# Layer 1 attention with the values stationary on TensorE, probabilities divided before their transposes, and expert chunks sent as two transfers

**Profile.** One profiled execution on the slowest core, in us unless ns is written; L12 is line 12 of the kernel. 1 busy time (PEld: TensorE's weight loads), 2 busy tenths in 40 slices (PEclk: granted clock), 3 DMA queues, 4 the chain that ended last, 5 costly groups with the idle time before them and its releaser, 6 DMA issues. The chain is left out here.

```text
span 228.4 us, 4632 instructions; the slowest of 8 cores (225.9 to 228.4 us)
## 1 busy us (share of the span) xinstructions
PE 213.2 (93%) x1547; PEld 194.2 (85%) x1547; DVE 142.7 (62%) x428; ACT 151.0 (66%) x363; POOL 157.6 (69%) x225
## 2 busy tenths in 40 slices
PE   6799989999999999999998998889999999998992
PEld 2589879998999999999994886779899899997991
DVE  2667757777646364554746598994887777463233
ACT  6578695769588595759485625679729769658311
POOL 8047489499919979816989875679968899932800
PEclk9999999999999999999999999979999999999799
DMA  5989949314187867452039650500532014410000
GB/s 127 290 242 297 329 182 299 119 56 155 52 254 232 316 193 279 136 202 95 0 98 270 246 197 0 197 0 3 189 120 85 0 41 158 149 50 0 0 3 23
DMA packets 6831, 32.46 MB, mean 142 GB/s; under 512 B 1159, under 2 KB 1816, under 8 KB 5016
## 3 DMA queue, kind: packets, MB, share of 16 engines
q1 hardware_dynamic: 6808, 32.17, 42.9%
HBM read 31.98 MB, written 0.13 MB: 141 GB/s over the span
## 5 line engine op out<-in xcount | busy, mean ns | idle before, releaser
L331 POOL TENSOR_TENSOR f_lo<-f_raw,f_hi 128x256 fp32r<-128x256 f32 (+2 forms) x117 | 83.8, 720 | 31.4 <-ACT f_hi L874 20.0
L331 POOL TENSOR_TENSOR a_lo<-a_raw,a_hi 128x256 fp32r<-128x256 f32 x52 | 38.6, 742 | 8.7 <-ACT a_hi L853 5.3
L431 PE MATMUL ps<-f_hi,xt_hi 128*128 128x352 f32 x72 | 24.0, 334 | 0.1
L433 PE MATMUL ps<-f_hi,xt_lo 128*128 128x352 f32 x72 | 23.7, 329 | 0.0
L432 PE MATMUL ps<-f_lo,xt_hi 128*128 128x352 f32 x72 | 23.6, 328 | 0.0
L1202 DVE SCALAR_TENSOR_TENSOR sil<-th,ps 128x352 f32<-128x352 f32 x19 | 9.9, 520 | 19.8 <-ACT th L836 19.8
L874 ACT ACTIVATE f_hi<-f_raw 128x704 fp32r<-128x704 f32 x26 | 19.3, 803 | 0.0
L431 PE MATMUL ps<-a_hi,xt_hi 128*128 128x256 f32 (+1 forms) x56 | 17.6, 314 | 1.6 <-DVE qt_lo L1396 1.1
L1301 DVE CUSTOM_DVE_ANT_0 ps<-ps,first 128x128 f32<-128x128 f32 (+1 forms) x32 | 10.9, 381 | 11.9 <-PE ps L568 11.9
L1012 ACT ACTIVATE prb<-ps,negmax 128x256 f32<-128x256 f32 x32 | 14.8, 477 | 4.5 <-DVE negmax L1420 4.5
L1104 DVE TENSOR_TENSOR ht_lo<-ps,ht_hi 120x384 fp32r<-120x384 f32 x19 | 10.5, 555 | 11.5 <-ACT ht_hi L842 11.5
(11 more groups left out here) (188 smaller groups left out, 699.8 us busy)
## 6 DMA issues: line engine op xcount, KB each, us to landing
f_raw<-in_ff SPq DMA_DIRECT2D x14, 1088.0 KB, 6.5
a_raw<-in_att SPq DMA_DIRECT2D x12, 768.0 KB, 7.6
a_raw<-in_q SPq DMA_DIRECT2D x4, 512.0 KB, 6.7
w_out<-in_att SPq DMA_DIRECT2D x4, 512.0 KB, 9.5
bqkv<-in_bqkv SPq DMA_DIRECT2D x3, 512.0 KB
xs<-in_x SPq DMA_DIRECT2D x2, 256.0 KB, 6.5
first<-in_first SPq DMA_DIRECT2D x1, 312.0 KB, 7.9
rope<-in_rope SPq DMA_DIRECT2D x1, 256.0 KB
```

What stands on the lines that cost most here:

```text
L331: last = nc.gpsimd.tensor_tensor(lo[:, c], raw[:, c], hi[:, c], ALU.subtract)
L431: nc.tensor.matmul(dst, l_hi, r_hi, start=start, stop=False)
L433: return nc.tensor.matmul(dst, l_lo, r_hi, start=False, stop=stop)
```

**Timings so far.**

- median of 3 runs: 229.97 us (229.07 to 230.74)
- the profiled execution: 230.25 us, its slowest core spans 228.4 us
- spans of the 8 cores: 225.9 to 228.4 us, granted TensorE clock 0.985 to 1.000
- busy, share of the span: PE 93%, PEld 85%, DVE 62%, ACT 66%, POOL 69%
- chain that ended last: PE 30% of the span; L729 (attended values) 6%, its largest line
- L729 PE, 128x64, x128: 15.5 us busy
- L741 PE, transposes of the attended values, x16: 3.6 us busy
- L1040 ACT, copy of 128x256, x8: 384 ns each
- L331 POOL, low parts of the expert weights, x117: 83.8 us busy, 720 ns each

**Reference program.**

```python
for layer in (0, 1):
    xn = layernorm(x)
    s = attention(xn)          # layer 0: 16 heads of 128; layer 1: 32 heads of 64
    g = silu(experts(xn))      # layer 0: 8 experts + shared; layer 1: 16 experts + shared
    x = x + s * g
# attention of layer 1: 8 key-value groups, 4 query heads each, T = 128, head width 64
logits = jnp.einsum('bqhmd,bkhd->bhmqk', q, k) * SM_SCALE     # causal
m = jnp.max(logits, -1, keepdims=True)
e = jnp.exp(logits - m)
w = e / (jnp.sum(e, -1, keepdims=True) + jnp.exp(sinks - m))
out = jnp.einsum('bhmqk,bkhd->bqhmd', w, v).reshape(B, T, 32 * 64)
return out @ out_w.T + out_b
```

**Change tried.** The attended values of a group were 8 matmuls with a 128x128 tile of transposed probabilities stationary and 64 columns of values streamed; their result, by tokens, was divided by the sums on VectorE, transposed twice on TensorE, and copied. Now a 128x64 tile of values is stationary and the probabilities of two heads (256 columns) are streamed, even heads into the lower 64 partitions of the output, odd heads into the upper 64: 4 matmuls for each group, and the result is already transposed. The division moves ahead of the transposes of the probabilities, heads 0 and 1 on VectorE, 2 and 3 on ScalarE. Each expert chunk comes as two transfers, gate and up first, each waiting for its own part of the buffer. The last chunk's gate and up parts are split on ScalarE and GpSimd in step 8 instead of 9, and in layer 0 ScalarE does its tanh ahead of the splits.

```diff
-SPLITS = ((1, 4, 7, 10, 13, 16), (1, 2, 3, 5, 6, 7, 9))
+SPLITS = ((1, 4, 7, 10, 13, 16), (1, 2, 3, 5, 6, 7, 8))
...
+            def ff_gate_up(n):
+                m = n - RAW_F
+                if m >= 0:
+                    sp.wait_ge(sem("f_lo"), m + 1)
+                if m == 0:
+                    sp.wait_ge(sem("up_lo"), 1)
+                sp.dma_start(f_raw[:, n % RAW_F, 0:DOWN], experts(n)[:, 0:DOWN]).then_inc(f_in[n % RAW_F], 16)
+
+            def ff_down(n):
                 m = n - RAW_F
                 if m >= 0:
                     sp.wait_ge(sem("d_lo"), m + 1)
-                src = t["ff0"][n] if n < CHUNKS[0] else t["ff1"][n - CHUNKS[0]]
-                sp.dma_start(f_raw[:, n % RAW_F, :], src).then_inc(f_in[n % RAW_F], 16)
+                sp.dma_start(f_raw[:, n % RAW_F, DOWN:W_FF], experts(n)[:, DOWN:W_FF]).then_inc(d_in[n % RAW_F], 16)
+
+            def ff(n):
+                ff_gate_up(n)
+                ff_down(n)
...
             def probs_transposes1(g, half):
-                pe.wait_ge(sem("exp1"), g + 1)
+                pe.wait_ge(sem("norm1_second" if half else "norm1_first"), g + 1)
...
-                for i in range(M1):
-                    for tile in (PREV, OWN):
-                        last = nc.tensor.matmul(ps[:, B_O1, i * DH1:(i + 1) * DH1],
-                                                pt1[:, i, tile * P:(tile + 1) * P],
+                by_pair = pt1[:].rearrange("p (r j) n -> p r j n", j=2)
+                for tile in (PREV, OWN):
+                    for j in (0, 1):
+                        last = nc.tensor.matmul(ps[j * DH1:(j + 1) * DH1, B_O1, 0:TOK].rearrange("p (r n) -> p r n", r=2),
                                                 v1[:, cc % VALUES1, tile, gl * DH1:(gl + 1) * DH1],
+                                                by_pair[:, :, j, tile * P:(tile + 1) * P],
                                                 start=tile == PREV, stop=tile == OWN)
                 last.then_inc(sem("o_ps1"), 1)
-
-            def attended_transposes(g):
-                ...
...
+                if s in GATES[0]:
+                    tanh(0, GATES[0].index(s))
                 if s in SPLITS[0]:
                     for half in (0, 1):
                         ff_high(1 + SPLITS[0].index(s), half)
-                if s in GATES[0]:
-                    tanh(0, GATES[0].index(s))
...
             def attended_copy1(g):
-                act.wait_ge(sem("ot_ps"), g + 1)
+                act.wait_ge(sem("o_ps1"), g + 1)
...
+            def normalise_second1(g):
+                act.wait_ge(sem("rinv1"), g + 1)
+                for i in (2, 3):
+                    last = nc.scalar.activation(prb1[:, g % 2, i, :], prb1[:, g % 2, i, :], ACT.Copy, scale=rinv[:, g % 2, i:i + 1])
+                last.then_inc(sem("norm1_second"), 1)
...
+                if 0 <= s - 2 < G1:
+                    normalise_second1(s - 2)
...
-            def attended1(g):
-                ...
+            def normalise_first1(g):
                 dve.wait_ge(sem("rinv1"), g + 1)
+                for i in (0, 1):
+                    last = nc.vector.tensor_scalar(prb1[:, g % 2, i, :], prb1[:, g % 2, i, :], rinv[:, g % 2, i:i + 1], None, ALU.mult)
+                last.then_inc(sem("norm1_first"), 1)
...
                     rope_cosines(s // 2)
+                    sums1(s - 2)
+                    normalise_first1(s - 2)
                     rope_sum(s // 2)
...
-                if 0 <= s - 2 < G1:
+                if 0 <= s - 2 < G1 and s not in (4, 6):
                     sums1(s - 2)
+                    normalise_first1(s - 2)
```

More of the change, by code:

```diff
@@ L175, in program @@
             b13_hi=([BIAS_SETS * BIAS_P, BIAS_W], F32R), b13_lo=([BIAS_SETS * BIAS_P, BIAS_W], F32R))
-        q_b, q_r, k_b, k_a, k_s, k_r, v1, qt_hi, qt_lo, kt_hi, kt_lo, prb1, pt1, o1, o_t = group(
+        q_b, q_r, k_b, k_a, k_s, k_r, v1, qt_hi, qt_lo, kt_hi, kt_lo, prb1, pt1, o_t = group(
             q_b=([P, QC], F32), q_r=([P, QC], F32), k_b=([P, 2, 2 * DH1], F32),
@@ L180, in program @@
             qt_hi=([P, QC], F32R), qt_lo=([P, QC], F32R), kt_hi=([P, 2, TOK], F32R), kt_lo=([P, 2, TOK], F32R), prb1=([P, 2, M1, TOK], F32),
-            pt1=([P, M1, TOK], F32), o1=([P, 2, M1 * DH1], F32), o_t=([P, 2, 2 * P], F32))
+            pt1=([P, M1, TOK], F32), o_t=([P, 2, 2 * P], F32))
         FRONT = 2 * QC + 5 * 4 * DH1 + VALUES1 * 4 * DH1 + 2 * QC + 4 * TOK + M1 * TOK
@@ L216, in program @@
         f_in = [sem(f"f_in{i}") for i in range(RAW_F)]
+        d_in = [sem(f"d_in{i}") for i in range(RAW_F)]
         s_b13 = sem("b13_in")
@@ L243, in out_weights, with experts @@
                 sp.dma_start(w_out1[:, (PAIRS + cc) % OUTS, :], t["att1"][cc][:, O1:W_ATT1]).then_inc(o_in[cc], 16)
-            def ff(n):
+            def experts(n):
+                return t["ff0"][n] if n < CHUNKS[0] else t["ff1"][n - CHUNKS[0]]
+            def ff_gate_up(n):
[6 more added lines that the diff above has]
+            def ff_down(n):
                 m = n - RAW_F
@@ L249, in ff @@
                     sp.wait_ge(sem("d_lo"), m + 1)
-                if m == 0:
-                    sp.wait_ge(sem("up_lo"), 1)
-                src = t["ff0"][n] if n < CHUNKS[0] else t["ff1"][n - CHUNKS[0]]
-                sp.dma_start(f_raw[:, n % RAW_F, :], src).then_inc(f_in[n % RAW_F], 16)
+                sp.dma_start(f_raw[:, n % RAW_F, DOWN:W_FF], experts(n)[:, DOWN:W_FF]).then_inc(d_in[n % RAW_F], 16)
+            def ff(n):
+                ff_gate_up(n)
+                ff_down(n)
             x_tiles = t["x"].rearrange("(t p) d -> p t d", p=P)
@@ L263, in _ @@
                 att(n)
-            ff(0)
+            ff_gate_up(0)
             att(6)
-            ff(1)
+            ff_down(0)
+            ff_gate_up(1)
             att(7)
+            ff_down(1)
             sp.dma_start(b13[:], t["b13"]).then_inc(s_b13, 16)
+            att(8)
             ff(2)
-            att(8)
+            ff_gate_up(3)
             att(9)
-            ff(3)
+            ff_down(3)
             sp.wait_ge(sem("b13_parts"), 2)
@@ L723, in attend1 @@
                 if g > 0:
-                    pe.wait_ge(sem("o1"), g)
-                if g > 0:
                     pe.wait_ge(sem("o_t"), g)
-                for i in range(M1):
-                    for tile in (PREV, OWN):
-                        last = nc.tensor.matmul(ps[:, B_O1, i * DH1:(i + 1) * DH1],
-                                                pt1[:, i, tile * P:(tile + 1) * P],
+                by_pair = pt1[:].rearrange("p (r j) n -> p r j n", j=2)
+                for tile in (PREV, OWN):
+                    for j in (0, 1):
+                        last = nc.tensor.matmul(ps[j * DH1:(j + 1) * DH1, B_O1, 0:TOK].rearrange("p (r n) -> p r n", r=2),
                                                 v1[:, cc % VALUES1, tile, gl * DH1:(gl + 1) * DH1],
+                                                by_pair[:, :, j, tile * P:(tile + 1) * P],
                                                 start=tile == PREV, stop=tile == OWN)
                 last.then_inc(sem("o_ps1"), 1)
-            def attended_transposes(g):
[L736 to L742, removed]
             def out1(g):
@@ L775, in _ @@
                     pe.wait_ge(sem("hid0"), PIECES0)
-                if 0 <= s - 4 < G1 and s < STEPS1 - 1:
-                    attended_transposes(s - 4)
                 if s < 2 * CC and s not in (1, 2):
@@ L809, in _ @@
                     nc.tensor.transpose(ps[0:E[1] + 1, B_O1, 0:P], cw_1[:], ident[:]).then_inc(sem("cwt_ps"), 1)
-            attended_transposes(G1 - 1)
             out1(G1 - 1)
@@ L881, in down_high @@
                     act.wait_ge(sem("down0"), 2 * m + 2)
+                act.wait_ge(d_in[n % RAW_F], 16 * (n // RAW_F + 1))
                 nc.scalar.activation(f_hi[:, n % 2, DOWN:W_FF], f_raw[:, n % RAW_F, DOWN:W_FF], ACT.Copy)\
@@ L1036, in attended_copy1 @@
             def attended_copy1(g):
-                act.wait_ge(sem("ot_ps"), g + 1)
+                act.wait_ge(sem("o_ps1"), g + 1)
                 if g > 1:
                     act.wait_ge(sem("out1"), g - 1)
-                nc.scalar.activation(o_t[:, g % 2, :], ps[:, B_O1, TOK:2 * TOK], ACT.Copy).then_inc(sem("o_t"), 1)
+                nc.scalar.activation(o_t[:, g % 2, :], ps[:, B_O1, 0:TOK], ACT.Copy).then_inc(sem("o_t"), 1)
+            def normalise_second1(g):
[3 more added lines that the diff above has]
+                last.then_inc(sem("norm1_second"), 1)
             for s in range(STEPS1):
@@ L1431, in sums1 @@
                 nc.vector.reciprocal(rinv[:, g % 2, :], den[:, g % 2, :]).then_inc(sem("rinv1"), 1)
-            def attended1(g):
-                dve.wait_ge(sem("o_ps1"), g + 1)
+            def normalise_first1(g):
                 dve.wait_ge(sem("rinv1"), g + 1)
[L1436 to L1441, removed]
+                for i in (0, 1):
```

(4 more changed lines are left out.)

**Forecast.** The prediction took TensorE to set the pace in layer 1, with GpSimd close behind. It summed 230.0 - 9.9 (TensorE time saved) + 4.5 (not landing) - 1.5 (last chunk) = 223.1 us, predicting 223 us, range 218.5 to 228.

**After the run.** The kernel now needs 2.2% more time.

| | before | after |
|---|---|---|
| median on the same chip | 230.36 us (4 runs) | 235.47 us (4 runs) |
| ratio, 95% interval | | 1.0215 (1.0174 to 1.0255) |
| profiled execution | 230.25 us | 234.82 us |
| spans of the cores | 225.9 to 228.4 us | 228.7 to 233.0 us |
| granted TensorE clock, mean by core | 0.985 to 1.000 | 0.958 to 0.990 |

The change made the kernel 2.2% slower, where 3% faster was forecast. Of the experiment in which ScalarE alone multiplied, two of four executions were disturbed (one die ran at a lower clock), so it has two times and no ratio with an interval.

What follows compares the result with a forecast made beforehand.

Steps and rivals of the forecast that it cites:

- Two column halves run abreast: Layer 1, attended values: 8 records of 256 columns run two abreast, 0.86 us for a group instead of 1.73, saving 0.87.
- 9.9 were forecast: TensorE time saved in layer 1: eight groups at 1.24 us, from the attended values and the two transposes behind them.
- I take off 4.5 us: Layer 1: 4.5 us of the saving lost to added VectorE and ScalarE multiplications before the transposes and to GpSimd's cap.
- GpSimd as the cap: Layer 1, steps that split a chunk: GpSimd, 9.00 us busy of 10, limits the gain; counted within the 4.5 us.
- 1.5 us back at the last chunk: Last chunk: with its split a step earlier, TensorE's 1.03 us wait for ScalarE's copy and GpSimd's idling shrink, gaining 1.5 us.
- The strongest way to the other side: Attention: column halves not abreast (1.72 us replaces 1.73), transposes delayed some 0.5 us every step; about 231 us, no own chance.

**Why the prediction was wrong.**

The direction was wrong: 223 us was forecast (218.5 to 228), 235.47 us was measured. The main cause is the division, which the new matmuls force ahead of the transposes. With the division left out the kernel took 224.64 us, 0.967 of before; with it, 1.0215. It costs 5.5%, some 12.6 us (give or take 2.4).

- **Two column halves run abreast: right.** The prediction took the new matmuls, which write to the two column halves, to run two at a time. The attended values of a group fell from 1.73 to 1.01 us (0.86 forecast), and the two transposes behind them are gone. In total 15.5 + 3.6 us became 8.7 us, so 10.4 us were saved where 9.9 were forecast. The Trainium skill, "TensorE: Matmul & The Clock Gate", section "Why this matters for your kernels", says that small outputs put on different partition slices run at the same time; the trace agrees with 1.01 us for 8 records of 256 columns, where 4 records as wide over the full array take 0.86.
- **"I take off 4.5 us" for the division and GpSimd: the step that failed.** It priced the extra instructions, and took TensorE to be the one bound because it showed 10.00 us busy of 10. The division alone cost 12.6 us. And TensorE's saved time did not all land even without it: only 7.7 us of 230.4 were gained (5.4 to 9.9 by the interval), of which the chunk part, run alone, gives 1.6. The division had three costs:
  - *The wait of the transposes, 2.1%, most of it through the clock (see below).* With all four multiplications done on the same engines but beside the chain, the kernel stood at 1.0004. In the changed kernel the transposes of a step could not start until sums, reciprocals and division were through, and these stood behind other work of VectorE. In one step of the slowest core: exponentials done at 177.27 us, sums begun at 179.50, division done at 181.86. The waits were 6.1 to 7.8 us on each core. With the sums and VectorE's division moved ahead of that work the kernel took 230.94 us, 0.996 of before.
  - *ScalarE's two multiplications, about 3.0%.* Done beside the chain and alone, they gave 0.997 (from two executions) against 0.967 without them. They last 0.9 us for a group and stand right ahead of the copy of the transposed hidden values, for which VectorE and then TensorE wait. Eight groups at 0.9 us are 7.2 us, and 3.0% of 230 us is 6.9 us. That they land in full is not shown by this: over six steps on one core they cost 3.5 us, 0.6 for a group, and they also made ScalarE wait 2.0 to 2.4 us for the reciprocals. ScalarE's busy share of 66% had hidden that they cost so much.
  - *VectorE's two, 1.4%* (226.78 us with them alone beside the chain, 0.981). Together the two engines cost 3.4%, less than the sum of 4.4%; that they partly run at the same time would explain it, but the difference is within the uncertainty of these prices.
- **The clock: not in the sum.** Where TensorE idled 2.18 us, the granted clock fell from 1.00 to 0.50 (1.2 GHz) for some 6 us on the slowest core. The three cores on which this happened there span 232.6 to 233.0 us; a fourth that waited as long (2.19 us) kept 1.00 and spans 229.3. The new matmuls are not the cause: without the division the clock was 0.992 to 1.000. A comparison of cores, not an experiment, says that most of the 2.1% is clock: in four executions of the changed kernel, 19 of the 32 cores had a mean clock below 0.977 and a median span of 232.3 us, the other 13 one of 229.3. With all four multiplications beside the chain no core was below 0.978, and the 25 cores at 0.978 to 0.982 had a median span of 228.9. At a like clock the two kernels are thus 0.4 us apart, or 1.3 if one allows that the kernel before took 230.4 us when the one was measured and 231.3 when the other was; 2.1% would be 4.9 us. Why equal waits lower the clock on one core and not on another stays open.
- **GpSimd as the cap: not seen.** It was to limit the steps that split a chunk. In the changed kernel GpSimd's busy share fell from 69% to 67%, and TensorE's waits name VectorE.
- **1.5 us back at the last chunk: right.** The transfers in two parts and the earlier last split, run alone on the kernel before, gained 0.7%, 1.6 us, and the gain lies behind the scores of step 9: 18.0 us from there to the last output product, where it was 19.4 to 20.2.
- **The strongest way to the other side**, as the prediction called its rival, named part of the cause with the wrong size: a delay of the transposes by 0.5 us in every step and 231 us, and only together with column halves that do not overlap. The halves did overlap, and the transposes waited up to 2.4 us in a step. It left out that ScalarE's multiplications hold up the work behind them.

What stays open: whether ScalarE's multiplications would cost less behind the copy of the hidden values. Their price shows that they are on the chain, not that another place in the queue is free; it wasn't tried.

**What to carry to other kernels.**

When work moves from behind a product to ahead of it, price the longer chain and not only the instructions: take the time at which the last input is ready, add what stands ahead in the engine's queue, and compare it with the time at which the consumer wants it. In a hand-ordered pipeline an engine at 66% can be as critical as one at 100%. Look at what its queue does right behind the place where something is put in, and who waits for that.

**What the runs showed of the hardware.**

- The division of two heads on VectorE (two multiplications of 128x256 in SBUF) took 0.62 us where GpSimd was idle and 1.09 to 1.66 us where it fell beside GpSimd's subtractions of the chunk's weights; single ones ranged from 0.34 to 0.89 us. ScalarE's, 0.49 to 0.54 us each, did not stretch. The Trainium skill, "SBUF — State Buffer", section "Summary: rules for kernel authors", says that of a VectorE operation in a two-port mode and a GpSimd operation the second to issue is blocked until the first has finished; the stretch would fit that, but no run here shows the mode of these multiplications or takes GpSimd away.
- Waits of the same length gave different clocks on different cores of one execution. Behind a wait of 2.18 us three cores fell to 0.50, and a fourth, with 2.19 us, kept 1.00. The mean granted clock by core lay between 0.958 and 0.990, and the spans between 228.7 and 233.0 us.
